# Routing tables of all experts made at once from one-hots by rank

### Which function is being tuned?

```python
E, M, K, C = 64, 176, 6, 96
logits = x @ gate_weight.T                       # x: 1024 x 256 after layer norm
scores = softmax(logits)
_, gidx = top_k(scores.reshape(T, 8, 8).max(axis=-1), 3)
tmp_scores = where(expert's group in gidx, scores, 0)
topk_w, topk_i = top_k(tmp_scores, K)
flat = topk_i.reshape(-1)
oh = one_hot(flat, E)
pos = sum(cumsum(oh, axis=0) * oh, axis=-1) - 1
slot = flat * C + minimum(pos, C - 1)
tok = arange(T * K) // K
buf = zeros((E * C, H)).at[slot].set(x[tok]).reshape(E, C, H)
g, u = einsum('ech,emh->ecm', buf, Wg), einsum('ech,emh->ecm', buf, Wu)
out = einsum('ecm,ehm->ech', silu(g) * u, Wd).reshape(E * C, H)
y = sum(out[slot].reshape(T, K, H) * topk_w[..., None], axis=1)
shared = silu(x @ Sg.T) * (x @ Su.T) @ Sd.T
return y + shared
```

### What was edited?

The one-hots are now made by rank: `chose` holds, for each token and each of its 6 choices, a one-hot over the 64 experts in bf16. Three products with it (`who`: token within its tile plus one, first token of the tile, rank) lie beside each other, 192 columns. Each token's slot for each of its 6 choices is picked out by `chose` (`slot_k`, `slot_h`, `slot_t`), and compared with 1 to 96 (`where`: 8 x 6 x 96 elements per partition). 48 matmuls add `where` times `who` into one 96 x 192 table, all experts' at once, and five instructions of VectorE make `src_i` and `dst_i` from it. The weights no longer pass the table: the 64 weights of a token are stored behind its row in `h_rows`, so that a gathered row has 320 numbers, and `weigh` takes the expert's column of it. The per-expert `one_hot`, `table` and `tables` are gone, as is ScalarE's copy of the destinations; GpSimd's queue of gathers and scatters is written out without a loop, with its bounds set once. TensorE now makes the table after the last `shared_pair`, ahead of the transpose of `w_over` and of the end of the shared expert.

```diff
-        h_rows = nc.dram_tensor("h_rows", (T, D), F32, kind="Internal").ap()
+        h_rows = nc.dram_tensor("h_rows", (T, HW), F32, kind="Internal").ap()
...
-                sp.dma_start(h_rows[j * P:(j + 1) * P, :], xn_s[:, j, :]).then_inc(s["h_stored"], 16)
+                sp.dma_start(h_rows[j * P:(j + 1) * P, 0:D], xn_s[:, j, :]).then_inc(s["h_stored"], 16)
+
+            sp.wait_ge(s["chose_ready"], 1)
+            sp.dma_start(h_rows[:, D:HW].rearrange("(j p) e -> p j e", p=P), w_te[:, :, :]).then_inc(s["w_stored"], 16)
...
-            bound = pool.alloc_register()
-            def gather(e, turn, i):
-                pool.wait_ge(s["tab_moved"], turn * (RING // 2) + i // 2 + 1)
+            pool.wait_ge(s["h_stored"], 16 * TILES)
+            pool.wait_ge(s["w_stored"], 16)
+            pool.wait_ge(s["src_ready"], 1)
+            last_token = pool.alloc_register()
+            pool.reg_add(last_token, pool.zero_reg, T - 1)
+            last_row = pool.alloc_register()
+            pool.reg_add(last_row, pool.zero_reg, Y_ROWS + E - 1)
+            def gather(e):
                 at_least(pool, s["xeT_made"], e - RING + 1)
-                pool.wait_ge(s["h_stored"], 16 * TILES)
-                pool.reg_add(bound, pool.zero_reg, T - 1)
-                pool.indirect_dma_start(xe[:, i, :], None, h_rows, bass.IndirectOffsetOnAxis(ap=src_now[:, i:i + 1], axis=0),
-                                        bounds_check=bound, oob_is_err=False).then_inc(gathered[i], 16)
-            def scatter(e, i):
+                at_least(pool, s["w_ready"], e - RING + 1)
+                pool.indirect_dma_start(xe[:, e % RING, :], None, h_rows, bass.IndirectOffsetOnAxis(ap=src_i[:, e:e + 1], axis=0),
+                                        bounds_check=last_token, oob_is_err=False).then_inc(gathered[e % RING], 16)
+            def scatter(e):
                 pool.wait_ge(s["oe_moved"], e + 1)
-                pool.wait_ge(s["y_zeroed"], 32 * TILES)
-                pool.reg_add(bound, pool.zero_reg, Y_ROWS + E - 1)
-                pool.indirect_dma_start(y_rows, bass.IndirectOffsetOnAxis(ap=dst_now[:, i:i + 1], axis=0), oe[:, i, :], None,
-                                        bounds_check=bound, oob_is_err=False).then_inc(scattered[i], 16)
-            add_shared(TILES - 2, 0)
+                pool.indirect_dma_start(y_rows, bass.IndirectOffsetOnAxis(ap=dst_i[:, e:e + 1], axis=0), oe[:, e % RING, :], None,
+                                        bounds_check=last_row, oob_is_err=False).then_inc(scattered[e % RING], 16)
             for e in range(RING // 2):
-                gather(e, 0, e)
-            add_shared(TILES - 1, 1)
+                gather(e)
+            for j in (TILES - 2, TILES - 1):
+                add_shared(j, j % 2)
             for e in range(RING // 2, RING):
-                gather(e, 0, e)
-            def turn(r, last=False):
-                for i in range(RING):
-                    scatter(r * RING + i, i)
-                    if not last:
-                        gather(r * RING + i + RING, r + 1, i)
-            turn(0)
-            with pool.Fori(1, TURNS - 1) as r:
-                turn(r)
-            turn(TURNS - 1, True)
+                gather(e)
+            pool.wait_ge(s["dst_ready"], 1)
+            pool.wait_ge(s["y_zeroed"], 32 * TILES)
+            for e in range(E):
+                scatter(e)
+                if e + RING < E:
+                    gather(e + RING)
...
-                nc.scalar.copy(dst_now[:, i:i + 1], col(dst_f, e))
-                nc.scalar.mul(oe[:, i, :], ps[0:CAP, 4 + i % 2, 0:D], col(w_slot, e)).then_inc(s["oe_moved"], 1)
+                act.wait_ge(s["w_ready"], e + 1)
+                nc.scalar.mul(oe[:, i, :], ps[0:CAP, 4 + i % 2, 0:D], w_slot[:, i:i + 1]).then_inc(s["oe_moved"], 1)
...
-                chosen = i8f[:, :, n:n + 1].broadcast_to(wide)
-                if n == 0:
-                    link(nc.vector.tensor_tensor(rank1[:, :, :], experts, chosen, ALU.is_equal))
-                    continue
-                link(nc.vector.tensor_tensor(oh[:, :, :], experts, chosen, ALU.is_equal))
-                link(nc.vector.scalar_tensor_tensor(out=rank1[:, :, :], in0=oh[:, :, :], scalar=float(n + 1),
-                                                    in1=rank1[:, :, :], op0=ALU.mult, op1=ALU.add))
-            nc.vector.tensor_scalar(mask_b[:, :, :], rank1[:, :, :], 0.0, None, ALU.is_gt).then_inc(s["mask_ready"], 1)
-            link(nc.vector.tensor_scalar(mask[:, :, :], rank1[:, :, :], 0.0, None, ALU.is_gt))
-            link(nc.vector.tensor_tensor(w_te[:, :, :], tmp[:, :, :], mask[:, :, :], ALU.mult))
...
+                ins = nc.vector.tensor_tensor(chose[:, :, n, :], experts, i8f[:, :, n:n + 1].broadcast_to(wide), ALU.is_equal)
+            link(ins)
+            half = TOPK // 2
+            link(nc.vector.tensor_tensor(chose_sum[:, :, :, :], chose[:, :, 0:half, :], chose[:, :, half:TOPK, :], ALU.add))
+            link(nc.vector.tensor_tensor(mask_b[:, :, :], chose_sum[:, :, 0, :], chose_sum[:, :, 1, :], ALU.add))
+            nc.vector.tensor_tensor(mask_b[:, :, :], mask_b[:, :, :], chose_sum[:, :, 2, :], ALU.add).then_inc(s["mask_ready"], 1)
+            dve.wait_ge(s["mask_ready"], 1)
+            nc.vector.tensor_tensor(w_te[:, :, :], tmp[:, :, :], mask_b[:, :, :], ALU.mult).then_inc(s["chose_ready"], 1)
+            nc.vector.tensor_scalar(who[:, :, :, 0, :].rearrange("p j k e -> p (j k) e"),
+                                    chose[:, :, :, :].rearrange("p j k e -> p (j k) e"), iota_1[:, 0:1], None, ALU.mult)
+            for j in range(TILES):
+                nc.vector.tensor_scalar(who[:, j, :, 1, :], chose[:, j, :, :], float(P * j), None, ALU.mult)
+            for n in range(TOPK):
+                nc.vector.tensor_scalar(who[:, :, n, 2, :], chose[:, :, n, :], float(n), None, ALU.mult)
             dve.wait_ge(s["pos_made"], 1)
             link(nc.vector.tensor_scalar(cnt1[:, :], ps[:, 6, 0:E], -1.0, None, ALU.add))
             link(nc.vector.tensor_tensor(ra[:, :, :], pos[:, :, :], last_one, ALU.is_equal))
             link(nc.vector.scalar_tensor_tensor(out=rb[:, :, :], in0=pos[:, :, :], scalar=float(CAP - 1), in1=ra[:, :, :],
                                                 op0=ALU.is_lt, op1=ALU.max))
-            link(nc.vector.tensor_tensor(rb[:, :, :], rb[:, :, :], mask[:, :, :], ALU.mult))
             link(nc.vector.tensor_scalar(ra[:, :, :], pos[:, :, :], float(CAP - 1), 1.0, ALU.min, ALU.add))
-            link(nc.vector.tensor_tensor(ra[:, :, :], ra[:, :, :], rb[:, :, :], ALU.mult))
-            link(nc.vector.tensor_scalar(slot_of[:, :, 0:E], ra[:, :, :], -1.0, None, ALU.add))
+            link(nc.vector.tensor_tensor(slot_b[:, :, :], ra[:, :, :], rb[:, :, :], ALU.mult))
+            link(nc.vector.tensor_tensor(slot_k[:, :, :, :], chose[:, :, :, :],
+                                         slot_b[:, :, :].rearrange("p j (a e) -> p j a e", a=1).broadcast_to([P, TILES, TOPK, E]),
+                                         ALU.mult))
+            link(nc.vector.tensor_tensor(slot_h[:, :, :, :], slot_k[:, :, :, 0:E // 2], slot_k[:, :, :, E // 2:E], ALU.add))
+            with nc.allow_low_precision(reason="whole numbers up to 96"):
+                link(nc.vector.tensor_reduce(slot_t[:, :, :].rearrange("p j k -> p (j k)"),
+                                             slot_h[:, :, :, :].rearrange("p j k e -> p (j k) e"), AX.X, ALU.add))
+            for c in range(TILES // CHUNK):
+                tiles = slice(c * CHUNK, (c + 1) * CHUNK)
+                wide_c = [P, CHUNK * TOPK, CAP]
+                nc.vector.tensor_tensor(where[:, tiles, :, :].rearrange("p j k c -> p (j k) c"),
+                                        iota_c[:, :].rearrange("p (a n) -> p a n", a=1).broadcast_to(wide_c),
+                                        slot_t[:, tiles, :].rearrange("p j (k a) -> p (j k) a", a=1).broadcast_to(wide_c),
+                                        ALU.is_equal).then_inc(s["where_ready"], 1)
             nc.vector.scalar_tensor_tensor(out=w_over[:, :, :], in0=pos[:, :, :], scalar=float(CAP - 1),
                                            in1=w_te[:, :, :], op0=ALU.is_ge, op1=ALU.mult).then_inc(s["over_ready"], 1)
-            def one_hot(e, i):
...
-            def tables(e, i):
...
-            def move_xeT(e, i, wait_used=False):
+            dve.wait_ge(s["tab_made"], 1)
+            link(nc.vector.tensor_copy(tab[:, :], ps[0:CAP, TAB, 0:PARTS * E]))
+            link(nc.vector.tensor_tensor(src_f[:, :], tab[:, 0:E], tab[:, E:2 * E], ALU.add))
+            nc.vector.tensor_scalar(src_i[:, :], src_f[:, :], 1.0, -1.0, ALU.max, ALU.add).then_inc(s["src_ready"], 1)
+            link(nc.vector.scalar_tensor_tensor(out=dst_f[:, :], in0=src_f[:, :], scalar=float(TOPK),
+                                                in1=tab[:, 2 * E:3 * E], op0=ALU.mult, op1=ALU.add))
```

(136 more changed lines are left out.)

10 lines of the change are left out of this document (removed).

### What did one profiled run look like?

The page is one execution under the profiler, slowest core; times in us unless marked ns, Lnnn a source line. Parts: engine busy times, 40 slices in busy tenths (PEclk is TensorE's granted clock), DMA queues, the critical chain, the costliest instruction groups (busy, mean ns, idle before and its releaser), DMA issues.

```text
span 669.1 us, 11763 instructions
## 1 busy us (share of the span) xinstructions
PE 572.7 (86%) x3510; PEld 431.7 (65%) x3510; DVE 364.5 (54%) x956; ACT 251.9 (38%) x633; POOL 272.8 (41%) x246
## 2 busy tenths in 40 slices
PE   2999999999999999628878688969999999999640
PEld 2888888888888888624445356747666666666430
DVE  5223313330333133567888559856767766676178
ACT  2532342234224322167676343314444343443300
POOL 2780121021102100047776115556777776767400
PEclk9999999999999999957999799979999999999855
DMA  8289220002000000083310010017888788886183
GB/s 281 64 327 316 79 67 31 30 18 77 0 0 0 0 0 0 0 228 102 103 54 1 0 64 0 1 51 227 260 245 249 248 255 243 243 257 208 53 322 121
DMA packets 43570, 80.77 MB, mean 121 GB/s; under 512 B 5899, under 2 KB 19445, under 8 KB 43541
## 3 DMA queue, kind: packets, MB, share of 16 engines
q1 hardware_dynamic: 37397, 68.34, 32.3%
q0 software_dynamic: 6144, 12.08, 6.2%
HBM read 65.18 MB, written 15.73 MB: 121 GB/s over the span
## 4 chain that ended last, share of the span: by engine, by line
PE 63%; DVE 18%; issue 7%; ACT 4%; DMA 3%; SPq 2%; POOL 1%; DVEq 1%; POOLq 0%; ACTq 0%
PE ps L1172 24%; PE ps L1439 8%; PE ps L1459 5%; PE ps L1203 4%; PE ps L1216 4%; PE ps L1420 4%; DVE ohs L1061 4%; PE ps L1326 3%; DVE ysum L1144 3%; DVE aT_lo L860 2%; PE ps L1225 2%; PE ps L1379 2%; ACT aT_hi L600 2%; PE ps L1313 1%; DVE mx L933 1%
## 5 line engine op out<-in xcount | busy, mean ns | idle before, releaser
L434 POOL TENSOR_TENSOR w_lo<-w_raw,w_hi 128x1024 fp32r<-128x1024 f32 x16 | 38.0, 2382 | 170.8 <-ACT w_hi L588 170.8
L1439 PE MATMUL ps<-wgu_s,xeT 128*96 128x352 f32 x256 | 90.6, 477 | 0.4 <-DVE xeT L1087 0.4
L541 POOL DMA_INDIRECT xe<-h_rows,src_now x64 | 68.5, 1070 | 40.3 <-DVE dst_f L1079 28.8
L549 POOL DMA_INDIRECT y_rows<-oe,dst_now x64 | 65.6, 1026 | 23.4 <-issue 16.8
L1459 PE MATMUL ps<-wd_s,heT 96*96 96x256 f32 x256 | 65.8, 380 | 0.0
L1061 DVE TENSOR_TENSOR ohs<-slot_of,iota_c 128x768 bf16<-128x768 bf16 x65 | 61.9, 952 | 0.0
L1172 PE MATMUL ps<-w_hi,xT_hi 128*128 128x512 f32 x128 | 53.6, 419 | 0.0
L837 DVE COPY kv_s<-ps 64x260 f32<-64x260 f32 x32 | 13.6, 426 | 67.4 <-PE ps L1203 67.2
L1172 PE MATMUL ps<-w_hi,xT_lo 128*128 128x512 f32 x128 | 50.3, 393 | 0.0
L1172 PE MATMUL ps<-w_lo,xT_hi 128*128 128x512 f32 x128 | 50.0, 391 | 0.0
L1439 PEld LDWEIGHTS ps<-wgu_s,xeT 128*96 128x96 f32 x256 | 37.8, 166 | 18.7 <-issue 1.7
(11 more groups left out here) (177 smaller groups left out, 1319.5 us busy)
## 6 DMA issues: line engine op xcount, KB each, us to landing
wgu_s<-in_wgu SPq DMA_DIRECT2D x64, 352.0 KB, 4.1
wd_s<-in_wd SPq DMA_DIRECT2D x64, 176.0 KB
y_rows<-zeros SPq DMA_DIRECT2D x16, 384.0 KB, 5.9
y_t<-y_rows SPq DMA_DIRECT2D x8, 768.0 KB, 4.7
k_raw<-in_ctx SPq DMA_DIRECT2D x24, 128.0 KB, 2.4
q_raw<-q_rows SPq DMA_DIRECT2D x24, 128.0 KB, 2.7
w_raw<-in_wq SPq DMA_DIRECT2D x4, 512.0 KB, 5.6
w_raw<-in_wk SPq DMA_DIRECT2D x4, 512.0 KB, 3.9
```

The costliest lines, as they stand in the source:

```text
L434: pool.tensor_tensor(w_lo[:, part, :], w_raw[:, part, :], w_hi[:, part, :].bitcast(F32), ALU.subtract).then_inc(s["w_lo_ready"], 1)
L541: pool.indirect_dma_start(xe[:, i, :], None, h_rows, bass.IndirectOffsetOnAxis(ap=src_now[:, i:i + 1], axis=0), bounds_check=bound, oob_is ...
L549: pool.indirect_dma_start(y_rows, bass.IndirectOffsetOnAxis(ap=dst_now[:, i:i + 1], axis=0), oe[:, i, :], None, bounds_check=bound, oob_is ...
L1439: ins = pe.matmul(ps[0:CAP, i % 2, 0:2 * M], xeT[:, i % 2, k, :], wgu_s[:, i % RING, k * 2 * M:(k + 1) * 2 * M], start=(k == 0), stop=(k = ...
```

### How long did it take before?

| | before |
|---|---|
| median of 3 runs | 667.93 us (667.52 to 668.73) |
| span of the profiled execution | 669.1 us |
| busy share of the span: TensorE, VectorE, ScalarE, GpSimd | 86%, 54%, 38%, 41% |
| stretch 500 to 550 us: TensorE, VectorE, GpSimd busy | 49.1, 34.5, 35.8 us |
| the same stretch: granted clock, DMA share, bytes moved | 1.00, 0.81, 249 GB/s |
| stretch 550 to 600 us: DMA share, bytes moved | 0.84, 248 GB/s |

### Faster or slower?

The edit saved 3.9% of the run time.

The changed kernel takes 641.76 us in the median of four launches (641.06 to 642.68), the kernel before 668.26 us (667.52 to 668.73): 26.5 us less, a ratio of 0.961 with a 95% interval of 0.959 to 0.963. The prediction was 652 us with a range of 643 to 660, so the way was right and the gain was over half as large again. The profiled launches span 669.1 and 640.7 us, 28.4 apart, which is 1.9 us more than the medians are: the profiled launch of the kernel before was a slower one of its kind.

The account below looks back on a forecast made before the run. The prediction took TensorE to bound the expert loop before, with GpSimd and the DMA engines near behind after the change. From 667.9 us it took 17 us off for the loop and added 1 us net at its start: about 652 us, range 643 to 660.

Parts of the forecast that it names:

- TensorE bounds the loop before, and the table is a large part of its step: Expert loop before: TensorE is the bound at 2.92 us per expert, 2.38 us in the last turn without tables.
- six small instructions of VectorE: Expert loop: small VectorE instructions that the change takes off each step, with the one-hot and eight table matmuls.
- A new step of 2.62 us, held by GpSimd at about 2.7 us with some of it hidden: Expert loop after: gather 1.04, scatter 1.05 and gaps of 0.3 us, partly hidden by the ring of eight; saves 17 us.
- 57 steps of the forecast: Expert loop between 450 and 616 us: 57 steps, each 0.30 us shorter, giving 17 us.
- Less register work shortens GpSimd's gap, for perhaps 2.55 us: Expert loop: without the loop's register work, GpSimd perhaps needs 2.55 us per expert, not about 2.7.
- The DMA engines need 2.5 us an expert: Expert loop: DMA engines busy 2.4 us per expert before; rows a quarter longer bring that to 2.5 us.
- The feared choking that keeps an expert at 2.9 us: Expert loop: gathers, scatters and weight loads choke the DMA engines, leaving the later start alone: 672 us; slower given 0.05.
- The first expert starts 4 to 5 us later: Ahead of the loop: first gather about 3 us later, shared expert queued behind the table, first expert 4 to 5 later.
- the new slot products and comparisons: Ahead of the loop on VectorE: slot products and `where` take about 12 us, so the table is complete near 438 us.
- The first three experts win 4 us back: Start of the loop: the first three experts, no longer interleaved with tables, win back 4 us.
- The end is unchanged: After the expert loop: the end of the kernel was claimed to stay unchanged.
- 643 us if GpSimd and DMA keep out of the way: Whole kernel: 643 us if GpSimd and DMA do not limit TensorE's about 2.42 us of work per expert.

### Why was the prediction right in its way and too small in its size?

The main cause of the measured 26.5 us: the table's work left the loop over the experts, and its mean step fell from 2.88 to 2.49 us over 61 experts, which is 23.8 us. Where the loop ran evenly, TensorE needed 2.91 us an expert before: 2.38 of its own work, 0.40 for the eight 96-column matmuls of the table, and 0.13, by difference, of waiting for VectorE. After the change it needs 2.38, and GpSimd, with one gather and one scatter in 2.54 us, is the slowest. With the eight matmuls per expert put back on TensorE alone, the changed kernel took 658.6 us; with a comparison of the size of the one-hot (0.95 us) put back on VectorE alone, 656.1 us, because it holds GpSimd up; with both, 658.1 us. Each alone takes about half of the gain away or a little more (13 and 16 us by the ratios to the kernel before), and they do not add. What both together leave of the gain is in part the waits for VectorE (a mean step of 2.75 us for 2.88, 8 us in all) and the start of the loop, where expert 2 still comes 2.7 us after expert 0 and not 9.5; the cause of this part is read from the traces.

The forecast was 652 us, at least 643, and the kernel took 641.8. What failed is the price of GpSimd's issue in the new loop, and with it the size of the step: 2.62 us were forecast, and the loop ran at 2.54 and with its ends at 2.50. The start of the loop was the second term set too small.

- **TensorE bounds the loop before, and the table is a large part of its step: right.** With the matmuls alone back, the chain was TensorE's own work with a step of 2.78 us, against 2.38 without. The other 0.13 us of the 2.91 before were waiting: in every second step the chain went from the table's matmuls through VectorE's small instructions and its one-hot back to TensorE. This is read from the traces; no run put that wait back alone. The six small instructions of VectorE that the forecast takes off each step came once for two experts (17 of each for 34 experts from 500 to 600 us).
- **A new step of 2.62 us, held by GpSimd at about 2.7 us with some of it hidden: the term that was mis-sized.** The even step is 2.54 us, and with the experts at both ends of the loop at 2.38 the 57 steps of the forecast took 2.50 in the mean. They saved 166.1 - 142.5 = 23.6 us where 17 were forecast. GpSimd was named rightly as the next limit: with the DMA traffic cut so that the DMA engines' busy share fell from 0.97 to 0.71, GpSimd went on issuing without a pause and the kernel took 639.4 us. The mistake was to carry 1.04 and 1.05 us for a gather and a scatter over from the kernel before. These means held waiting caused by the very instruction that the change removes. Without the one-hot the two take 0.98 and 0.96 us. In the trace before, each issue that began while a one-hot had 0.16 us or more to run took longer, and ended 0.82 to 0.85 us after the one-hot's end (52 issues from 460 to 615 us). With a comparison of the same size back the gather took 1.30 us in the mean and single ones 1.94; with a reduction of the same length but one input in SBUF they stayed at 0.97 and 0.96, and the kernel at 643.2 us.
- **Less register work shortens GpSimd's gap, for perhaps 2.55 us: wrong, though the number came out.** The bounds are now set once, and the gap between two indirect DMAs is 0.30 us as before. That the step is 2.54 us all the same is luck: it comes from the shorter issues.
- **The DMA engines need 2.5 us an expert: not shown.** With the scatters replaced by plain stores of the same bytes, which takes half of GpSimd's work away, the kernel took 640.8 us, with a step of 2.45 us in the mean, and TensorE waited for weight loads of 11 to 12 us. But each of these loads was issued behind a store in the same queue, which waited for the expert's result, so the run doesn't tell a full DMA engine from a late load. With less traffic and GpSimd's work unchanged the step was 2.46 us. The feared choking that keeps an expert at 2.9 us did not come: bytes rose from 249 to 300 GB/s.
- **The first expert starts 4 to 5 us later: nearly right.** Counted from the start of the routing it is 3.7 us in five runs of the changed kernel with an edit in the expert loop alone (54.2 to 54.3 us for 50.6 before). The profiled launch of the changed kernel itself shows 7.7: it lost 4.0 us in the shared expert, 1.7 of them in matmuls at the lower clock (granted 0.91 from 400 to 420 us), but had begun the routing 5.0 us earlier. The working behind it is off in places that cancel: at 0.95 us for 768 numbers the new slot products and comparisons make 13.3 us and not the 12 that were said, and they took 1.76 + 1.36 + 1.75 + 6.43 = 11.3 us.
- **The first three experts win 4 us back: too small.** Gate and up of the first three now follow each other in 1.35 us each (443.45, 444.80, 446.15), where expert 2 came 9.5 us after expert 0. That is 6.8 us. The forecast had the tables between them, but not the clock: before, TensorE waited for its first gather (busy 1.10 of the 3 us from 437 to 440) and then ran at a granted clock of 0.50, from 442 to 446 us, which made these experts 2.4 us longer. No run here brings this stretch back alone.
- **The end is unchanged: right**, 43.0 and 42.6 us from the last gate and up.
- **643 us if GpSimd and DMA keep out of the way:** this lower bound does not follow from its own terms. TensorE's 2.42 us an expert for 2.92 over 57 steps save 28.5 us and not 26, which gives 640 us.

The sum with the measured terms is -23.6 - 6.8 + 3.7 = -26.7 us, near the 26.5 of the medians. The part ahead of the routing differs by launch: it ended at 390.2 us in the profiled launch before, at 385.2 in that of the changed kernel, and between 386.0 and 390.2 in six further runs that are the changed kernel up to there. So these 5 us are not a gain of the change that the runs show.

### What carries over to other kernels?

A duration read from a row is one in that company: before it is carried into a forecast of the kernel without its neighbour, look at how it is spread. Before, the gathers and scatters fell into two kinds from 500 to 580 us, 0.95 to 0.97 us and 1.06 to 1.18, and the first kind was the price of the new kernel. When one engine is relieved, write down the step of every engine behind it: here GpSimd stood at 2.54 us behind TensorE's 2.91, so 0.37 of TensorE's 0.53 us could be won. An engine with time to spare that works beside GpSimd isn't free: the same 0.95 us on VectorE cost 14 us with two SBUF inputs and, by the ratio to the kernel before, nothing with one. And an edit that is to relieve one engine has to be checked for what it delays: the store moved to SyncE took GpSimd's work away and made the weight loads wait.

### What did the runs show of the hardware?

- The issue of an indirect DMA of 96 rows took 0.95 to 0.96 us (scatter) and 0.98 us (gather) in the changed kernel, every one from 500 to 580 us. That a gathered row now has 1280 bytes and not 1024 hardly matters: the shortest gathers of before took 0.96 to 0.97 us, with 0.30 us between two.
- A VectorE instruction with two SBUF inputs (0.95 us) held such an issue up until 0.82 to 0.86 us after its own end, in the kernel before (52 issues), with the comparison put back (32) and with both loads put back (55). An issue that isn't held takes 0.95 to 0.98 us, so the point at which it stands still seems to lie some 0.12 us after its start (an estimate from these numbers). With the comparison put back, issues were held by comparisons that began up to 0.18 us after them, and none of 18 by one that began 0.20 to 0.34 us after; one that began 0.13 us after (537.31 us) did not hold its issue either, so the edge is not sharp.
- The busy share of the DMA engines is no measure of the bytes they move. It was 0.96 at 275 GB/s with a step of 2.78 us (the eight matmuls put back), 0.97 at 300 GB/s with 2.54 (the changed kernel), and 0.98 at 311 GB/s with scatters replaced by stores.
- VectorE took 1.76 us for a product of 3072 bf16 numbers where one input has whole runs of 64 numbers in memory (0.57 ns each), and 6.43 us for 4608 in four comparisons where one input repeats each number 96 times (1.4 ns each).
